# Row transfers of two parts in three chained lanes, and a new table of slots

### What does this kernel compute?

```python
# x: (32, 128, 48, 48) float32
def block_0(x):                      # dynamic 3x3 depthwise kernels
    f = relu(einsum('oc,nchw->nohw', Wc, x) + bc)          # 128 -> 32 channels
    ...                                                    # dynW from the means and block maxima of x
    y = vmap(conv3x3)(f, dynW) + b_ad
    return einsum('oc,nchw->nohw', Wf, y) + bf
def block_1(x):                      # 8x8 windows, each attends to its 3x3 neighbours
    q, k, v = heads(x @ w_qkv.T + b_qkv)                   # 8 heads of 16
    p = softmax(mask(einsum('bhxyqd,bhxykd->bhxyqk', q * 16 ** -0.5, k9)))
    return (einsum('bhxyqk,bhxykd->bhxyqd', p, v9)) @ w_proj.T + b_proj
x = x + block_0(group_norm(x))
x = x + block_1(group_norm(x))
```

### Which lines change?

Each head's rows come by seven transfers in place of six. Five of them fill 32 rows, from two parts of 16 rows whose rows come to stand interleaved, or from one part twice; the other two, which make up the last 32 rows of q, move 16 rows each, to every second row. All 28 transfers of a unit are dealt out in turn to three lanes, each with a semaphore of its own, and SyncE waits for the transfer before in the same lane before it issues the next. The waits of TensorE and ScalarE for rows are on the three lanes. The six products of parts are the same as before, in another order of rows. The three tables of slots are new.

```diff
-ROW_BLOCKS = [(0, 3, 0), (48, 2, 1), (80, 1, 2)]
+ROW_LOADS = [("q", 0, 1, slice(0, 2)), ("k", 0, 1, (0, 0)), ("q", 32, 1, slice(0, 2)), ("k", 32, 1, (1, 1)),
+             ("q", 64, 2, slice(2, 3)), ("q", 65, 2, slice(0, 1)), ("k", 64, 1, slice(0, 3, 2))]
+LANES = 3
-LOADS_HEAD = 2 * len(ROW_BLOCKS)
+LOADS_HEAD = len(ROW_LOADS)
+def lane_count(heads, lane):
+    return len(range(lane, heads * LOADS_HEAD, LANES))
 PLAN = {
     0: {
-        "P2": [21.7, 24.7],
+        "P2": [15.8, 19.7],
-        "COPY": [26.4],
+        "COPY": [31.7],
-        "O": [27, 29.6, 31.1, 32.5, 34.5, 36.2, 37.8, 38.4],
+        "O": [38.7, 39.8, 43.6, 44.2, 46.7, 48.7, 49.8, 51.4],
-        "PLACE": [66],
-        "MT": [71.7],
+        "PLACE": [69.7],
+        "MT": [72],
...
     1: {
-        "QK1": [33, 35, 39.6, 43.1, 59.7, 66.7],
+        "QK1": [45.6, 48.4, 54.8, 59.7, 64.9, 66.2],
-        "ST0": [39.1, 67.3, 69.9, 70.8, 71.6, 75.3],
+        "ST0": [59.2, 65.8, 70.3, 70.5, 70.5, 74.4],
...
 MAX_AT = {                  # banks of maxima by slot
     0: [
-        0, 0, 0, 0, 0, 0, 0, 0, 0, 0, 0, 0, 0, 3, 2, 2, 1, 2, 2, 0,
+        0, 0, 0, 0, 0, 0, 0, 0, 0, 0, 0, 0, 0, 0, 0, 0, 3, 0, 2, 1,
...
     1: [
-        0, 0, 0, 0, 0, 0, 0, 0, 0, 3, 1, 1, 2, 1, 1, 2, 1, 0, 2, 1,
+        0, 0, 0, 0, 0, 0, 0, 0, 0, 0, 0, 0, 0, 0, 0, 1, 2, 0, 5, 0,
...
-        s_rows = [sem(f"head_rows_loaded{j}") for j in range(HG)]
+        s_rows = [sem(f"rows_loaded_lane{n}") for n in range(LANES)]
 # load_rows, on SyncE
-                for j in range(HG):
-                    q_from, k_from = slice(D * j, D * j + D), slice(64 + D * j, 64 + D * j + D)
-                    for row, n, k_part in ROW_BLOCKS:
-                        rows = slice(row, row + n * D)
-                        q_src = split[q_from, 0:n, :]
-                        k_src = split[k_from, k_part, :].unsqueeze(1).to_broadcast([D, n, HW])
-                        sp.dma_start(q_rows[rows, g * HG + j, :], q_src).then_inc(s_rows[j], 16)
-                        sp.dma_start(k_rows[rows, g * HG + j, :], k_src).then_inc(s_rows[j], 16)
+                for n in range(HG * LOADS_HEAD):
+                    lane = n % LANES
+                    if u > 0 or n >= LANES:
+                        sp.wait_ge(s_rows[lane], 16 * (lane_count(HG, lane) * u + n // LANES))
+                    j, r = divmod(n, LOADS_HEAD)
+                    of, row, step, parts = ROW_LOADS[r]
+                    t, at = (q_rows, D * j) if of == "q" else (k_rows, 64 + D * j)
+                    if isinstance(parts, tuple):
+                        part = split[at:at + D, parts[0], :].unsqueeze(1).to_broadcast([D, len(parts), HW])
+                    else:
+                        part = split[at:at + D, parts, :]
+                    last_row = row + (D - 1) * step if step > 1 else row + 2 * D - 1
+                    sp.dma_start(t[row:last_row + 1:step, g * HG + j, :], part).then_inc(s_rows[lane], 16)
 # max_step, on TensorE
-                    pe.wait_ge(s_rows[j], 16 * LOADS_HEAD * (u + 1))
+                    for lane in range(LANES):
+                        pe.wait_ge(s_rows[lane], 16 * (lane_count(HG, lane) * u + lane_count(j + 1, lane)))
 # before split is written anew, on ScalarE
-                    for j in range(HG):
-                        act.wait_ge(s_rows[j], 16 * LOADS_HEAD * unit_of(p, g, a))
+                    for lane in range(LANES):
+                        act.wait_ge(s_rows[lane], 16 * lane_count(HG, lane) * unit_of(p, g, a))
```

More of the change, by code:

```diff
@@ L160 @@
     0: {
-        "NP": [1.7, 3.3, 11, 11.2, 12.6, 12.7],
-        "P2": [21.7, 24.7],
[L163 to L167, removed]
-        "COPY": [26.4],
-        "N0": [26.4, 26.9, 30.8, 46.3, 51.4, 55.4],
-        "Y": [25.4, 26.1],
-        "O": [27, 29.6, 31.1, 32.5, 34.5, 36.2, 37.8, 38.4],
-        "ST1": [32.6, 33.5, 35.8, 37.9, 38.5, 39.6],
-        "N1": [59.3, 61.9, 70.8, 72.4, 76.6, 79.8],
@@ L174 @@
[L174 to L177, removed]
-        "PLACE": [66],
-        "MT": [71.7],
-    },
-    1: {
-        "NP": [2.4, 5.7, 7.2, 12.4, 25.7, 25.7],
-        "V": [0.3, 2.8, 4.8, 8, 27.9],
-        "N0": [27.8, 28.1, 30.3, 31.4, 42.5, 45.8],
-        "QK1": [33, 35, 39.6, 43.1, 59.7, 66.7],
-        "QM": [37.7, 41.8, 53.6, 57.2, 69.3, 70.3],
-        "P0": [49.2, 55],
-        "N1": [57.5, 57.6, 64.4, 64.7, 68.7, 68.9],
-        "ST0": [39.1, 67.3, 69.9, 70.8, 71.6, 75.3],
[L190 to L193, removed]
+        "NP": [0.9, 4, 5.4, 9.2, 9.6, 15.8],
@@ new lines @@
+        "P2": [15.8, 19.7],
+        "XN0": [9.1, 12, 12.5],
+        "PN": [9.2],
+        "F": [13.1, 17.4, 22.8, 24.7, 26.2, 28.5],
+        "A": [9.5, 11.2],
+        "DYN": [28.2],
+        "COPY": [31.7],
+        "N0": [30, 31.1, 38.7, 44.2, 47.7, 48.7],
+        "Y": [30.7, 32.7],
+        "O": [38.7, 39.8, 43.6, 44.2, 46.7, 48.7, 49.8, 51.4],
+        "ST1": [44.3, 45.7, 47.4, 50.2, 52, 53],
+        "N1": [59.4, 59.4, 73.9, 74.6, 74.8, 74.9],
+        "GM1": [56.2],
+        "GV1": [58.6],
@@ new lines @@
+        "XN1": [59.8, 60.3, 70.4],
+        "QK0": [63.5, 65, 68.3, 69.9, 73.6, 76.7],
+        "PLACE": [69.7],
+        "MT": [72],
+    },
+    1: {
+        "NP": [1.2, 4.6, 12.1, 16.9, 17.6, 20.1],
+        "V": [6.3, 8.4, 10.4, 12.1, 28.6],
+        "N0": [27, 30.9, 30.9, 39.5, 46.4, 47.7],
+        "QK1": [45.6, 48.4, 54.8, 59.7, 64.9, 66.2],
+        "QM": [50.5, 55.2, 56.3, 63.9, 70.1, 72.8],
+        "P0": [52.5, 56.2],
+        "N1": [57.6, 60.8, 62.6, 65.9, 68.1, 68.3],
+        "ST0": [59.2, 65.8, 70.3, 70.5, 70.5, 74.4],
+        "PLACE": [65.3],
+        "P1": [70.4, 72],
+        "PM": [76.4, 77.9, 78.2],
+        "MT": [68.3],
@@ L194 @@
         "GM0": [76.3],
-        "GV0": [79.3],
+        "GV0": [78.4],
     },
@@ L212 @@
 OUT_AT = {
-    0: [(2, 3), (2,), (2, 3), (1, 2), (1, 2), (0,), (0, 3), (0, 2), (3,), (0, 3), (2, 3), (0, 2), (1, 2, 3), (1, 2), (3,), (0, 2), (1, 2, 3), (2, 3), (0, 2, 3), (2,)],
-    1: [(1, 2), (1,), (1, 3), (0, 3), (0, 1), (1, 2), (1,), (0, 2), (0, 1, 2), (1,), (0, 2), (1, 3), (0, 2), (1,), (0, 3), (2, 3), (1, 2, 3), (2, 3), (1, 2, 3), (1, 2)],
+    0: [(1, 3), (1, 3), (2,), (2, 3), (0, 2, 3), (1, 3), (3,), (2, 3), (1, 2, 3), (2, 3), (1, 2, 3), (0, 1), (0, 3), (0, 1), (2, 3), (0, 2), (0, 1, 2), (0, 3), (0, 2, 3), (1,)],
+    1: [(0,), (1, 2), (2,), (1, 3), (0, 2), (1,), (3,), (0, 3), (0, 2, 3), (1, 3), (2, 3), (0,), (0, 2), (0, 1), (1,), (2,), (1, 2), (1, 3), (3,), (1, 2)],
 }
```

### Where does the old version spend its time?

One profiled execution on the slowest core, in us unless ns is written; L12 is line 12 of the kernel. 1 busy time (PEld: TensorE's weight loads), 2 busy tenths in 40 slices (PEclk: granted clock), 3 DMA queues, 4 the chain that ended last, 5 costly groups with the idle time before them and its releaser, 6 DMA issues.

```text
span 4560.5 us, 252953 instructions
## 1 busy us (share of the span) xinstructions
PE 4139.1 (91%) x115608; PEld 2749.8 (60%) x115608; DVE 3709.4 (81%) x7431; ACT 3222.4 (71%) x6689; POOL 1159.6 (25%) x1484
## 2 busy tenths in 40 slices
PE   4899999999999989999999899999999999999998
PEld 1466666666666656666666666666666666666664
DVE  3788888888888878888888789888889888888874
ACT  1477677777777767677777677777777777776776
POOL 1222222222223222223222222222222222222220
PEclk9799999999999999999999999999999999999999
DMA  2244343343343343432443433443433443433431
GB/s 47 57 95 83 68 91 62 78 94 77 74 91 60 81 94 66 82 76 64 94 91 65 86 68 72 94 79 71 91 64 76 94 84 67 91 64 75 94 62 36
DMA packets 161308, 348.50 MB, mean 76 GB/s; under 512 B 44801, under 2 KB 94593, under 8 KB 156145
## 3 DMA queue, kind: packets, MB, share of 16 engines
q1 hardware_dynamic: 160240, 332.32, 36.3%
HBM read 38.85 MB, written 37.75 MB: 17 GB/s over the span
## 4 chain that ended last, share of the span: by engine, by line
PE 64%; DVE 18%; ACT 7%; issue 6%; DMA 3%; SPq 2%; POOL 0%; ACTq 0%; POOLq 0%; DVEq 0%
PE misc L699 17%; PE mxp L699 17%; PE score L699 16%; PE acc_a L699 9%; DVE block_pair L1129 6%; PE acc_b L699 5%; ACT probs L969 4%; DVE block_side L1129 4%; DMA q_rows<-side_hl 2%; DVE rest L1096 2%; ACT split L935 1%; DMA k_rows<-split 1%; DVE split L1099 1%; ACT v_tok L951 1%; DVE turned L1167 1%
## 5 line engine op out<-in xcount | busy, mean ns | idle before, releaser
L969 ACT ACTIVATE probs<-score 128x512 f32<-128x512 f32 (+2 forms) x5120 | 2568.7, 533 | 796.4 <-PE score L699 722.5
L1129 DVE TENSOR_REDUCE block_pair<-mxp 128x4 f32<-128x512 f32 x3072 | 1912.2, 677 | 315.3 <-PE mxp L699 307.3
L699 PE MATMUL score<-q_rows,k_rows 104*32 104x256 bf16 (+2 forms) x36864 | 1919.1, 271 | 170.9 <-ACT probs L969 82.3
L699 PE MATMUL mxp<-k_rows,q_rows 96*32 96x256 bf16 (+2 forms) x38912 | 1483.5, 260 | 101.1 <-issue 87.2
L699 PEld LDWEIGHTS score<-q_rows,k_rows 104*32 104x32 bf16 x36864 | 964.5, 96 | 938.4 <-ACT probs L969 467.2
L699 PEld LDWEIGHTS mxp<-k_rows,q_rows 96*32 96x32 bf16 x38912 | 939.9, 97 | 296.0 <-issue 127.1
L699 PE MATMUL acc_a<-probs,v_tok 128*17 128x256 f32 (+4 forms) x15360 | 978.7, 336 | 21.9 <-issue 18.0
L1129 DVE TENSOR_REDUCE block_side<-mxp 128x8 f32<-128x512 f32 x1024 | 650.2, 679 | 90.4 <-PE mxp L699 86.9
L699 PEld LDWEIGHTS acc_a<-probs,v_tok 128*17 128x17 f32 x15360 | 423.4, 98 | 187.1 <-issue 83.6
L642 POOL TENSOR_TENSOR split<-rest,split 128x384 bf16<-128x384 f32 x384 | 355.7, 929 | 704.6 <-DVE split L1099 442.2
L699 PE MATMUL acc_b<-probs,v_tok 128*17 128x256 f32 (+2 forms) x8704 | 506.9, 299 | 6.4 <-issue 6.3
(11 more groups left out here) (82 smaller groups left out, 2784.8 us busy)
## 6 DMA issues: line engine op xcount, KB each, us to landing
q_rows<-split SPq DMA_DIRECT2D x256, 216.0 KB, 4.2
k_rows<-split SPq DMA_DIRECT2D x256, 216.0 KB, 4.8
x_in<-in_x SPq DMA_DIRECT2D x32, 1152.0 KB, 7.3
q_rows<-split SPq DMA_DIRECT2D x256, 144.0 KB, 4.8
k_rows<-split SPq DMA_DIRECT2D x256, 144.0 KB, 4.1
out<-x_old SPq DMA_DIRECT2D x96, 384.0 KB, 2.7
v_tok<-v_tok SPq DMA_DIRECT2D x256, 102.0 KB, 3.9
q_rows<-split SPq DMA_DIRECT2D x256, 72.0 KB, 3.2
```

The costliest lines, as they stand in the source:

```text
L699: last = nc.tensor.matmul(o[part, :], lhsT[:, part], rhs, start=start, stop=stop, skip_group_check=True)
L969: nc.scalar.activation(probs[s % 2][:, j, 0:w], score[n % 2][:, 0:w], ACT.Exp).then_inc(s_ex, 1)
L1129: nc.vector.tensor_reduce(dst, src, AX.X, ALU.max).then_inc(s_mr, 1)
```

### How fast was the old version?

| | us |
|---|---|
| median of 3 runs | 4560.03 |
| lowest and highest | 4547.85, 4560.59 |
| the profiled execution's own time | 4562.34 |
| its span in the profile | 4560.5 |
| TensorE matmul busy (91%) | 4139.1 |
| VectorE busy (81%) | 3709.4 |
| ScalarE busy (71%) | 3222.4 |
| transfers of the kernel's queue, share of 16 DMA engines | 36.3% |

### What was predicted before the run?

The prediction took TensorE to set the pace, stalled by instruction fetches behind row transfers. From 4560 us it took off 65 for shorter stalls and added 10 for the new tables: 4505 us, range 4425 to 4590 us.

### What happened to the run time?

The kernel now needs 0.77% more time.

| | before | after |
|---|---|---|
| median of 4 runs, us | 4557.52 | 4588.52 |
| lowest and highest, us | 4547.85, 4560.59 | 4581.82, 4599.70 |
| the profiled execution's own time, us | 4562.34 | 4599.70 |
| its span, us | 4560.5 | 4597.9 |

The ratio of the times is 1.0077, with a 95% interval from 1.0055 to 1.0099: the change made the kernel slower by 0.8%; between the medians lie 31 us.

What follows compares the result with a forecast made beforehand.

Steps and rivals of the forecast that it cites:

- What bounds the kernel: TensorE while rows arrive: about 165 us lost over 31 loops; 130 us of waits without releaser, read as late instruction fetches.
- lets three transfers be under way in place of as many as the queue takes: Row transfers: same bytes with only three under way should shorten TensorE's stalls ahead of maxima and scores.
- The gain: TensorE's waits ahead of maxima (87.2 us) and scores (43.2 us): half of the 130 us comes back, 65 us.
- The time of the rows: 28 transfers in three lanes, 9.3 rounds: estimated 3.3 us a round, 31 us of a phase of some 71 us.
- The charge for the new tables: VectorE: maxima start later, in slots 16 and 15, and later work is packed closer; 10 us charged over the run.
- The rival: Rounds stay near 4.8 us, VectorE full at phase end, one microsecond lost a phase: 4624 us; chance of slower 0.24.

### Why was the prediction wrong?

The main cause: **the new tables of slots cost 2.7%, and the better form of the transfers gives back only 2.0%.** In steps that can be multiplied: the two-part transfers alone, with the old tables and no lanes, took 0.9801 of the time before; the new tables on top of that took 1.0070; the lanes on top of both 1.0077, which is the change. By these ratios, in microseconds of 4557, that is about 91 gained, 123 lost, and 3 for the lanes, which is within the measurement.

The order of the steps matters. Put on the two-part transfers first, under the old tables, the lanes raise 0.9801 to 1.0620, and the new tables then take it back to 1.0077. So with lanes the new tables are the better ones: what lost is lanes and new tables together (1.0077), against two-part transfers with neither (0.9801), and the prediction had no cost for the lanes and next to none for the tables.

- *What bounds the kernel.* The prediction said that TensorE stands where the rows arrive, and that the waits for which the profile names no releaser come from its instructions' fetches standing behind a backlog of row transfers. The first half held, and those waits ahead of maxima and scores were 130.4 us before and 45.4 us after. For the second half the trace has times that fit, and no run that moved the fetches alone. Of all 109 stalls of TensorE without a releaser and over half a microsecond in the trace before, 96 end between 1.3 and 1.7 us after a packet of the instruction queue is done; at moments drawn at random this is so for 8%. All 96 packets lie where the kernel's transfers kept the DMA engines over 0.6 busy (from 3 us before a packet to its end), and they took no longer than the others (1.02 against 1.12 us on average); that they stood behind row transfers is not shown. The Trainium skill's page "Runtime: NRT & Kernel Launch" ("Instruction fetch mechanics") says that a sequencer streams its instructions through a DMA queue of its own in blocks of 16 KiB, and calls the cost of crossing a block mostly hidden. The trace agrees on the blocks (908 packets, 14.88 MB in the instruction queue, 16.4 KB each); if the 96 stalls are such crossings, it doesn't on the cost, as they add up to 143 us here.
- *Which part of the change shortens the stalls.* That the kernel "lets three transfers be under way in place of as many as the queue takes" was to shorten the stalls: this step failed. What the change won here it won by the form of the transfers. With two-part transfers and no lanes at all the two waits, ahead of maxima and of scores, fell from 130.4 to 68.6 us under the old tables, and from 115.4 to 49.8 us under the new; the lanes took them from 49.8 only to 45.4 us. Why the form does it was not tried. (Under the old tables the lanes did take them from 68.6 to 10.6 us, in a kernel that was stopped so often for late rows that it took 8% longer than without lanes; how much of that is the lanes, and how much that a standing engine needs its instructions later, no run tells apart. In two kernels without lanes, with the slots of the maxima taken from one set of tables and most other pieces from the other, which took 4902.61 and 4741.22 us, they fell too, to 27.1 and 29.1 us.) As many as the queue takes was not many: before, 24 transfers went out in 23.9 us and landed 3.2 to 4.8 us after issue, 4.1 on average, so some four were under way, against three.
- *The gain.* 65 us was taken as half of the 130. The two waits gave 85 us, so the size was near, though not for the reason given. All of TensorE's idle time, span less busy time, went only from 421 to 406 us, since other waits grew, and its busy time, in which short waits hide, rose from 4139.1 to 4191.9 us.
- *The time of the rows.* 3.3 us a round and 31 us of a phase was right in size: in the changed kernel the 28 transfers go out over 31.1 us (median), against 22.1 us when none waits for another. The reason given, fewer under way, was not: without lanes the same transfers land in 3.4 us too. In the new tables the 31 us are no loss. With the old tables and the lanes the kernel took 4833 us, 6.2% more than before: there ScalarE waited 5.9 us in each phase 1 for the last rows, the store, the copy and the pieces behind them came late, and TensorE's granted clock was lower (0.956 against 0.981 of full speed).
- *The charge for the new tables.* "I charge 10 us for that over the run", for maxima that start later and are packed closer: this is the term that decided the outcome, and it was too small by a factor of over ten. With the old transfers the new tables cost 3.1% (4698 us), with the two-part ones 2.7%, about 123 us. Where it shows: the share of VectorE on the chain of waits rises from 21 to 37%, and the time that TensorE's weight loads wait for a bank of maxima from 60.9 to 156.2 us, when nothing but the tables is exchanged. The prediction saw the condition (late start of the maxima, VectorE full later on) and gave its price no row.
- *The rival.* The strongest way to the other side was rounds that stay at 4.8 us, with VectorE full at the end of each phase. The rounds didn't (3.4 us from issue to landing), but waits for VectorE behind a late start of its work did come. It priced one microsecond a phase, 64 us; in the traces the new tables cost 4.4 us in a loop of two phases, the two-part transfers paid for 3.8 of it, and the lanes added 0.7.

That the new tables cost time is shown by exchange, with either form of transfers, as long as there are no lanes. That late maxima are the greater part of it is not shown. Giving the old tables the new maxima made 1.078 of the time before, and giving phase 1 of the new tables its old maxima made 1.0405: each table's pieces fit its own maxima, and neither hybrid separates them.

### What carries over to other kernels?

When a change brings a new transfer scheme and a new schedule together, price each on its own: exchange the tables alone and see what they cost, then the transfers alone, as here the best of the kernels tried (2.0% under before) had only one of the three parts. Before a cap on transfers under way is credited with anything, divide the landing time by the spacing of the issues: here that gave four under way against a cap of three, and the cap spread the same 28 transfers from 22.1 to 31.1 us. And in a schedule of slots, look for the engine that goes idle early in a phase and full late in it: there a later start may have to be paid, as the waits for VectorE suggest here.

### What did the runs show of the hardware?

The same 28 two-part transfers take more time of the DMA engines when they are held to three lanes, with the same packets and bytes. Under the new tables, without lanes:

```profile
q1 hardware_dynamic: 164336, 332.34, 34.7%
```

With lanes:

```profile
q1 hardware_dynamic: 164336, 332.34, 39.1%
```

Over spans of 4577.9 and 4597.9 us that is 1589 and 1798 us. A packet of 4608 bytes takes 395 ns without lanes and 464 ns with them, on average over each trace (424 ns before the change). Under the old tables it is the same: 393 ns without lanes and 463 ns with them. Fewer transfers under way didn't make their packets faster; why they were slower was not tried.
